# A DLRM tower on one core: three banks taken in turn, and a write of 512 numbers between two gathers

### Which function is being tuned?

```python
e = jnp.stack([tbl_0[ids[:, 0]], ..., tbl_25[ids[:, 25]]], axis=1)          # 2048 x 26 x 128
combined = jnp.concatenate([dense_features[:, None, :], e], axis=1)         # 2048 x 27 x 128
interactions = jnp.einsum('bnd,bmd->bnm', combined, combined)[:, triu_i, triu_j]   # 351 pairs
z = jnp.concatenate([dense_features, interactions], axis=1)
h = jnp.concatenate([z, r_dense_features], axis=1)                          # 2048 x 607
h = jnp.maximum(h @ W_top1 + b_top1, 0.0)                                   # 512
h = jnp.maximum(h @ W_top2 + b_top2, 0.0)                                   # 256
y = h @ W_top3
```

### What does the change do?

The transposed groups of rows and the fetched items, which had two banks and one bank to themselves, share three banks in the order in which TensorE makes them, and each waits until what stood in its bank three turns earlier has been copied out. The banks stay three in number. The copies on ScalarE and VectorE read from the bank of their turn, and the loops over passes on these two engines are written out. The unread write has 512 numbers in each of 64 partitions instead of 448. The filler transposes at the end go to other banks, unchanged in number.

```diff
-        unread = y_wide[64:P, 0:448]
+        unread = y_wide[64:P]
...
-        vec_ps = [ps(f"vec_ps{k}", [P, 512]) for k in range(2)]
-        dots_ps = ps("dots_ps", [P, QS, SLOT])
         late_ps = ps("late_ps", [P, 2, 512])
         row_ps = late_ps[:, 0]
         row_of = {LONG: row_ps[:, 0:LONG], SHORT: row_ps[:, LONG:LONG + SHORT]}
-        fetch_ps = late_ps[:, 1, 0:R]
+        turn_ps = [late_ps[:, 1], *(ps(f"turn_ps{k}", [P, 512])[:] for k in range(2))]
+        dots_ps = ps("dots_ps", [P, QS, SLOT])
...
+        turns = []
+        for k in range(X):
+            turns.append(("item", 0, k))
+            if k in FIRST_TURNS:
+                turns.append(("rows", 0, FIRST_TURNS.index(k)))
+        for n in range(ROUNDS - 1):
+            if n:
+                turns += [("rows", 2 * n, 0), ("rows", 2 * n, 1), ("item", n + 1, 0)]
+                turns += [("rows", 2 * n, k) for k in range(2, NG)]
+                turns += [("item", n + 1, 1), ("item", n + 1, 2), *(("rows", 2 * n + 1, k) for k in range(NG))]
+            else:
+                turns += [("item", 1, 0), ("item", 1, 1), ("rows", 1, 0), ("rows", 1, 1), ("item", 1, 2)]
+                turns += [("rows", 1, k) for k in range(2, NG)]
+            turns += [("item", n + 1, k) for k in range(3, X)]
+        turns += [("rows", 2 * ROUNDS - 2, k) for k in range(NG)] + [("rows", 2 * ROUNDS - 1, k) for k in range(NG)]
+        turn_of = {turn: n for n, turn in enumerate(turns)}
+
+        def bank_of(*turn):
+            return turn_ps[turn_of[turn] % 3]
+
+        def taken(n):
+            kind, a, k = turns[n]
+            if kind == "item":
+                return fetched, a * X + k + 1
+            kk = a * NG + k
+            return (vecs_by_dve if kk % 2 else vecs_by_act), kk // 2 + 1
...
             def transpose_rows(i, v, ks):
-                    freed = vecs_by_dve if kk % 2 else vecs_by_act
-                    pe.wait_ge(freed, i * (2 * NG) + kk // 2 + 1)
+                    if turn_of["rows", i * 4 + v, k] >= 3:
+                        pe.wait_ge(*taken(turn_of["rows", i * 4 + v, k] - 3))
+                    bank = bank_of("rows", i * 4 + v, k)
                     for n, s in enumerate(group):
-                        last = pe.transpose(vec_ps[kk % 2][:, n * P:(n + 1) * P], rows[u][:, s, :], ident[:])
+                        last = pe.transpose(bank[:, n * P:(n + 1) * P], rows[u][:, s, :], ident[:])
...
             def fetch(i, r, k):
+                turn = turn_of["item", i * 2 + r + 1, k]
+                bank = turn_ps[turn % 3][:, 0:R]
...
-                    if h == 0 and not (static(items) and items == 0):
-                        pe.wait_ge(fetched, items)
+                    if h == 0 and turn >= 3:
+                        pe.wait_ge(*taken(turn - 3))
...
-                            last = pe.matmul(fetch_ps, part[0:KP, T0[k] + t, :], ...
+                            last = pe.matmul(bank, part[0:KP, T0[k] + t, :], ...
```

More of the change, by code:

```diff
@@ L224, in ids_count @@
             return i * (2 * (X // NB) * 16) + (first_loads(k % NB) + r * (X // NB) + k // NB + 1) * 16
+        turns = []
[14 more added lines that the diff above has]
+        turn_of = {turn: n for n, turn in enumerate(turns)}
+        assert len(turn_of) == len(turns) == ROUNDS * (X + 2 * NG)
+        def bank_of(*turn):
[6 more added lines that the diff above has]
+            return (vecs_by_dve if kk % 2 else vecs_by_act), kk // 2 + 1
         def passes(eng, step, last_step):
@@ L228, in passes, with written_out @@
             with eng.Fori(0, PASSES - 1) as i:
+                step((i, 1), (i, 0))
+                step((i + 1, 0), (i, 1))
+            last_step(PASSES - 1)
+        def written_out(step, last_step):
+            step((0, 0), None)
+            for i in range(PASSES - 1):
                 step((i, 1), (i, 0))
@@ L396, in transpose_rows @@
                     group = groups[k]
-                    kk = v * NG + k
                     n_gathers = len([s for s in group if ORDER[s]])
@@ L413, in dots @@
                 if u == 0:
-                    end = (v + 1) * NG
-                    pe.wait_ge(vecs_by_act, i * (2 * NG) + (end + 1) // 2 + 1)
-                    pe.wait_ge(vecs_by_dve, i * (2 * NG) + end // 2 + 1)
+                    end = (i * 4 + v + 1) * NG
+                    pe.wait_ge(vecs_by_act, (end + 1) // 2)
+                    pe.wait_ge(vecs_by_dve, end // 2)
                     if v % 2 == 0:
@@ L436, in fetch @@
             def fetch(i, r, k):
-                items, before = items_made(i, r, k), halves_made(i, r, k)
+                before = halves_made(i, r, k)
+                turn = turn_of["item", i * 2 + r + 1, k]
+                bank = turn_ps[turn % 3][:, 0:R]
                 for h, (a, n) in enumerate(PARTS[k]):
                     pe.wait_ge(compared, before + h + 1)
-                    if h == 0 and not (static(items) and items == 0):
-                        pe.wait_ge(fetched, items)
+                    if h == 0 and turn >= 3:
+                        pe.wait_ge(*taken(turn - 3))
                     for t in range(a, a + n):
                         for part in (t_hi, t_lo):
-                            last = pe.matmul(fetch_ps, part[0:KP, T0[k] + t, :], part_buffer(k, h)[0:KP, t - a, :],
+                            last = pe.matmul(bank, part[0:KP, T0[k] + t, :], part_buffer(k, h)[0:KP, t - a, :],
                                              start=(t == 0 and part is t_hi),
@@ L550, in last_step @@
                 layer2(i, 0, 0)
-                stay_busy(late_ps[:, 1], 14)
+                stay_busy(row_ps, 14)
                 transpose_rows(i, 3, (3,))
                 layer2(i, 0, 1)
-                stay_busy(late_ps[:, 1], 4)
+                stay_busy(row_ps, 4)
                 transpose_rows(i, 3, (4,))
@@ L559, in last_step @@
                 layer3(i, 0)
-                stay_busy(vec_ps[0], 20)
+                stay_busy(turn_ps[1], 20)
                 layer1(i, 1, *range(M1))
@@ L565, in last_step @@
                 layer3(i, 1)
[L568 to L572, removed]
+            written_out(step, last_step)
         def copy_vecs(eng, copy, i, v, k, done):
-            kk = v * NG + k
             a, n = groups[k][0], len(groups[k])
-            eng.wait_ge(transposed, i * (4 * NG) + groups_of(0) + kk + 1)
+            eng.wait_ge(transposed, groups_of(i * 4 + v) + k + 1)
             copy(vecs[v // 2][:, v % 2, :, a:a + n],
-                 vec_ps[kk % 2][:, 0:n * P].rearrange("p (f b) -> p b f", f=n)).then_inc(done, 1)
+                 bank_of("rows", i * 4 + v, k)[:, 0:n * P].rearrange("p (f b) -> p b f", f=n)).then_inc(done, 1)
         def products_of(q, a, n, place=dots_ps):
@@ L598, in copy_fetched @@
                     nc.scalar.copy(vecs[(r + 1) % 2][:, :, :, NR + k],
-                                   fetch_ps.rearrange("p (t b) -> p t b", t=2)).then_inc(fetched, 1)
-            act.sem_inc(vecs_by_act, 1)
+                                   bank_of("item", i * 2 + r + 1, k)[:, 0:R].rearrange("p (t b) -> p t b", t=2)).then_inc(fetched, 1)
             def split(n):
@@ L610, in take_vectors @@
                 for k in ks:
-                    assert (v * NG + k) % 2 == 0
+                    assert ((i * 4 + v) * NG + k) % 2 == 0
                     copy_vecs(act, nc.scalar.copy, i, v, k, vecs_by_act)
@@ L718, in last_step @@
                 rectify2(i, 1, 0, 1)
-            passes(act, step, last_step)
+            written_out(step, last_step)
         @block.vector
@@ L744, in compare @@
                         ALU.is_equal).then_inc(compared, 1)
-            dve.sem_inc(vecs_by_dve, 1)
             dve.wait_ge(rows_counted, 2)
@@ L779, in take_vectors @@
                 for k in ks:
-                    assert (v * NG + k) % 2 == 1
+                    assert ((i * 4 + v) * NG + k) % 2 == 1
                     copy_vecs(dve, dve.tensor_copy, i, v, k, vecs_by_dve)
@@ L874, in last_step @@
                 keep_y(i, 1)
-            passes(dve, step, last_step)
+            written_out(step, last_step)
 TABLES = [f"tbl_{f}" for f in range(26)]
```

### Where does the old version spend its time?

How to read it: one execution, slowest core, us unless ns; L and a number is a source line. 1 busy time by engine, 2 the same in 40 slices (tenths; PEclk the granted TensorE clock), 3 DMA queues, 4 the chain that set the end, 5 groups by cost and what they waited for, 6 DMA issues and landing times.

```text
span 477.8 us, 12263 instructions
## 1 busy us (share of the span) xinstructions
PE 418.1 (88%) x4198; PEld 390.1 (82%) x4198; DVE 338.4 (71%) x777; ACT 215.0 (45%) x719; POOL 401.7 (84%) x553
## 2 busy tenths in 40 slices
PE   0377786889999999999999979999899969998896
PEld 0276786879998998989998979899898959988785
DVE  3679788697588758876887757876878746855260
ACT  1154353454545355535553453535454453536251
POOL 7999998998998989899899898989989898898400
PEclk9999897899999999999999988999999997999999
DMA  7974325223222323223232313232222222211100
GB/s 183 239 196 127 80 59 149 69 60 80 56 68 68 82 63 66 66 68 79 61 73 61 77 47 73 61 83 64 61 73 61 70 54 67 67 51 41 27 3 0
DMA packets 25407, 36.24 MB, mean 76 GB/s; under 512 B 8043, under 2 KB 19111, under 8 KB 25350
## 3 DMA queue, kind: packets, MB, share of 16 engines
q0 software_dynamic: 8704, 17.84, 16.8%
q1 hardware_dynamic: 16646, 17.66, 13.5%
HBM read 35.47 MB, written 0.01 MB: 74 GB/s over the span
## 4 chain that ended last, share of the span: by engine, by line
POOL 65%; issue 27%; PE 3%; ACT 2%; POOLq 1%; DMA 1%; DVE 0%; ACTq 0%; DVEq 0%
POOL rows L372 36%; POOL y_wide L361 28%; PE mlp_ps L468 2%; ACT inter L624 1%; POOLq L360 1%; PE mlp_ps L477 1%; DMA rows<-in_tbl,idx_sb 1%; PE dots_ps L431 0%; DVE inter L789 0%; DMA idx_sb<-in_ids 0%; PE mlp_ps L484 0%; ACT x_hi L633 0%; ACT h_sb L640 0%; ACT h_sb L647 0%; PE vec_ps L407 0%
## 5 line engine op out<-in xcount | busy, mean ns | idle before, releaser
L372 POOL DMA_INDIRECT rows<-in_tbl,idx_sb x272 | 267.7, 984 | 45.6 <-POOL y_wide L361 43.8
L445 PE MATMUL late_ps<-onehot,t_hi 125*128 125x256 f32 x592 | 159.3, 305 | 33.7 <-DVE t_lo L754 20.8
L740 DVE TENSOR_TENSOR onehot<-ids_sb,late_ps 125x1024 fp32r<-125x1024 int32 (+2 forms) x154 | 165.6, 1133 | 10.0 <-DMA ids_sb<-in_ids_by_round 6.4
L789 DVE COPY_PREDICATED inter<-mask,dots_ps 27x48 f32<-27x48 int32 x496 | 103.0, 208 | 73.9 <-ACT inter L624 55.5
L445 PEld LDWEIGHTS late_ps<-onehot,t_hi 125*128 125x128 f32 x592 | 118.6, 200 | 43.4 <-DVE t_lo L754 27.9
L445 PE MATMUL late_ps<-onehot,t_lo 125*128 125x256 f32 x592 | 151.7, 292 | 0.0
L624 ACT COPY inter<-dots_ps 27x64 f32<-27x64 f32 x496 | 98.9, 199 | 79.3 <-PE dots_ps L431 61.6
L361 POOL MEMSET y_wide<- 64x448 f32 x272 | 133.8, 492 | 0.2
L431 PE MATMUL dots_ps<-vecs 128*64 128x54 f32 x1984 | 118.9, 226 | 1.5 <-ACT vecs L598 0.9
L431 PEld LDWEIGHTS dots_ps<-vecs 128*64 128x64 f32 x1984 | 114.9, 140 | 6.2 <-issue 2.8
L445 PEld LDWEIGHTS late_ps<-onehot,t_lo 125*128 125x128 f32 x592 | 119.2, 201 | 0.2
(11 more groups left out here) (43 smaller groups left out, 190.9 us busy)
## 6 DMA issues: line engine op xcount, KB each, us to landing
ids_sb<-in_ids_by_round SPq DMA_DIRECT2D x68, 125.0 KB
rows<-in_tbl,idx_sb POOLq DMA_INDIRECT x272
vecs<-in_tbl SPq DMA_DIRECT2D x8, 448.0 KB
rows<-in_r_dense_features SPq DMA_DIRECT2D x16, 64.0 KB
h_sb<-in_W_top_laid SPq DMA_DIRECT2D x2, 512.0 KB
vecs<-in_tbl SPq DMA_DIRECT2D x1, 560.0 KB
w_sb<-in_W_top SPq DMA_DIRECT2D x1, 512.0 KB
w_sb<-in_ids_by_round SPq DMA_DIRECT2D x1, 500.0 KB
```

Of the source, the lines that this page charges most:

```text
L372: nc.gpsimd.indirect_dma_start(out=rows[v % 2][:, s, :], out_offset=None, in_=tables[f - 1][:, :], in_offset=bass.IndirectOffsetOnAxis(ap= ...
L445: last = pe.matmul(fetch_ps, part[0:KP, T0[k] + t, :], part_buffer(k, h)[0:KP, t - a, :], start=(t == 0 and part is t_hi), stop=(t == KT[k ...
L740: dve.tensor_tensor(part_buffer(k, h)[0:KP, 0:n], home.rearrange("p (o r) -> p o r", o=1).to_broadcast([KP, n, R]), row_of[KT[k]][0:KP, a: ...
L789: dve.copy_predicated(inter_of(u, q, g, a, n), mask[g * 32:g * 32 + N, a:a + n].rearrange("p (j s) -> p j s", s=1).to_broadcast([N, n, QS] ...
```

### What were the times without the change?

| | us |
|---|---|
| median of 3 runs | 479.65 (477.24 to 480.15) |
| the profiled execution | 479.57 |
| its span | 477.8 |
| PE busy in it | 418.1 (88%) |
| POOL busy | 401.7 (84%) |
| PEld busy | 390.1 (82%) |
| DVE busy | 338.4 (71%) |
| ACT busy | 215.0 (45%) |

### What was expected?

The prediction took GpSimd's gathers, with the writes between them, to bound the kernel. It summed 479.65 + 16.2 for the longer write - 3 absorbed by gathers = 492.9, say 493 us, range 487 to 499.

### Faster or slower?

The kernel now needs 2.8% more time.

| | before | after |
|---|---|---|
| median of 10 runs, us | 478.77 (477.24 to 480.15) | 492.14 (490.90 to 493.73) |
| the profiled execution, us | 479.57 | 491.98 |
| its span, us | 477.8 | 490.3 |
| GpSimd's unread writes, busy us | 133.8 | 148.7 |
| GpSimd's gathers, busy us | 267.7 | 265.2 |

The changed kernel is slower: ratio 1.0276, 95% interval 1.0257 to 1.0296, or 13.4 us. The ratios here leave out disturbed runs. The experiments ran later, runs 1 to 4 on one chip and runs 5 and 6 on another, and there the unchanged kernel took 488 to 490 us instead of 478.8; each is told with the time of the kernel before on its own chip. Which chip the pair above ran on is not on record, so that nothing here tells a difference of the chips from one of the occasion.

The account below looks back on a forecast made before the run.

Parts of the forecast that it names:

- GpSimd's chain of gather and write sets the time: GpSimd: gathers and the writes between them bound the kernel until the last gather starts at 446.87 us.
- 64 more numbers cost 60 ns, 16.2 us over 272 writes: GpSimd's unread write: at 0.93 ns a number, the longer write lies wholly on the path and adds 16.2 us.
- 3 us of the gathers' waiting comes back: GpSimd's gathers: of 9.3 us mean excess over the median, the longer pause absorbs 3 us.
- The new banks count for nothing, since TensorE then waits for rows: TensorE: bank waits of 11.7 and 6.7 us go, but gathers come no sooner; nothing counted.
- The strongest way to the other side: GpSimd and TensorE: write only fills gather waiting, 18.4 us of bank waits leave the path, 476 us; no separate chance.
- A falling clock may add some us near the end: TensorE: slower gathers leave it idle more often; a lower granted clock near the end adds some us.

Follow-up runs that it names:

- runs 1 to 4: Three banks with 448 numbers: 477.99 us; old banks with 512: 492.02 us; old banks with 384: 571.38 us; three banks with 384: 546.05 us.
- runs 5 and 6: Three banks, writes of 384 plus two more behind each tile's last gather: 507.27, 508.31, 527.16 and 533.35 us; the kernel before, unchanged: 491.66 us.

### Why was the prediction right?

The prediction said 493 us, range 487 to 499, and 492.14 was measured. The main cause is the longer write between two of GpSimd's gathers, which paced the kernel before and after (65% and 66% of the chain of waits that ended last are GpSimd's): with the longer write alone the kernel took 492.0 us, the same as the whole change, and with the write taken back and the new banks kept it took 478.0 us, as the kernel before did in the main comparison (478.8). Both of these were measured on another occasion than the main comparison, on a chip where the kernel before took 488.2 us; why it was slower there is open.

- *GpSimd's chain of gather and write sets the time.* Right. The last gather starts 12.3 us later (446.87 to 459.17) and the span grew by 12.5; what comes behind it kept its length (30.9 and 31.1 us).
- *64 more numbers cost 60 ns, 16.2 us over 272 writes.* A little too much: the mean write went from 492 to 547 ns, 55 ns, 14.9 us in all. The price per number had been drawn from one write of 128 numbers (194 ns), which covered 128 partitions, and those of 448 in 64 partitions; from 448 to 512 it is 0.86 ns.
- *3 us of the gathers' waiting comes back.* Measured 2.5 us (267.7 to 265.2). The 3 us were a guess at a third of the gathers' 9.3 us above their shortest time. The typical gather gave nothing back: its median was 950 ns before and 953 after. The errors of the two terms (1.3 and 0.5 us) cancel in part: 13.2 us were forecast, 12.5 stand between the two traces and 13.4 between the medians. That the total comes out within 1 us is partly luck, for the sum also began at 479.65 us, the median of three executions, where that of ten was 478.77.
- *The new banks count for nothing, since TensorE then waits for rows.* Right for this pair and not beyond it. TensorE's wait for the copy of a fetched item fell from 11.7 to 2.0 us, and its wait for gathered rows rose from 9.6 to 28.5. With writes of 512 numbers old and new banks took 492.0 and 492.1 us. But on a chip where the kernel before took 488.2 us, the new banks with 448 numbers took 478.0. In the trace of the kernel before from another such chip (491.7 us) the chain that ended last ran through TensorE for 44%, not through GpSimd: there TensorE was the one that was late.
- *The strongest way to the other side*, a write that only fills time in which the gather would wait anyway, did not come: the median gather stayed at 950 to 953 ns. The prediction gave 476 us for this case; that time does not follow from its terms, since 18.4 us of bank waits off the path would leave 461.
- *A falling clock may add some us near the end.* The mean granted clock did fall, from 0.971 to 0.944, but the stretch behind the last gather grew by only 0.2 us.

Two neighbouring rows of GpSimd after the change show the new period, 1.66 us from one gather to the next; before it was 1.60.

```profile
300.62 0.95 POOL L410 DMA_INDIRECT rows<-in_tbl,idx_sb  x1 [0.16 <-POOL y_wide L399]
301.57 0.54 POOL L399 MEMSET y_wide<- 64x512 f32 x1
302.28 0.95 POOL L410 DMA_INDIRECT rows<-in_tbl,idx_sb  x1 [0.16 <-POOL y_wide L399]
```

The Trainium skill, in "Perfetto Trace Analysis", section "GPSIMD Engine Instruction", advises to treat the reported duration of a GpSimd instruction as unreliable and to time such instructions by the spacing of their starts. Here the two agree: the spacing grew by about 0.06 us, the reported write by 0.055.

What the prediction did not see is what the unread write is for. It treated it as plain cost, and for 448 against 512 numbers in the main comparison that is what it was. It is not in general: with 384 numbers the kernel took 571 us with the old banks and 546 with the new, when the same arithmetic gave 466 to 469. On the chip where the kernel before took 488.2 us the longer write cost only 3.8 us (492.0). With 512 numbers ScalarE's waits for late dot products were 1.4 us there; the kernel before on such a chip has 38.2 us of them. That the longer write pays for itself in part by taking these waits away fits, but is argued and not shown.

### What carries over to other kernels?

Where one engine paces the kernel without a gap, price a change by its instructions' durations times their count, and expect relief on the other engines to turn into waits for the pacing one. A pause between GpSimd's gathers that looks useless should be varied on the chip in both directions, and on more than one chip, before it is called a cost: here 54 ns less of it cost 68 us with the new banks and 83 with the old, against the same banks with 448 numbers on the same chip, and 54 to 55 ns more cost 4 us with the old banks on that chip and 13 for the whole change in the main comparison. A structure that takes waits away (three banks in turn) is worth something only where those waits are on the path: nothing where the gathers bound the kernel (492.0 and 492.1 us), 10 us where they did not (488.2 to 478.0) and 25 us with the write of 384 numbers (571.4 to 546.1).

### What did the runs show of the hardware?

**A gather outlasts its row in the profile.** The row says 0.95 us. The first data packet of a gather begins 1.66 us after the gather's start, in the median from 100 us of the span on, in each of the traces (1.655 to 1.665), whatever the write's length. The spacing of the starts was 1.55 us with 384 numbers, 1.60 with 448 and 1.66 with 512: with 384 and 448 a gather's first packet comes 0.11 and 0.06 us behind the start of the next gather, with 512 the two coincide to 0.01 us. The Trainium skill, in "Perfetto Trace Analysis", section "DMA Instruction — SWDGE (GPSIMD)", says that the profiled end of such an instruction is when the last descriptor has been made and not when the data has moved. The trace agrees that data comes later than the row's end, here with its very first packet 0.71 us behind it; the page lets a DMA engine begin even before that end, which no gather in steady state did here.

**The trace leaves out semaphore updates in part of each gather.** The recorded updates of the semaphores that TensorE, VectorE and ScalarE raise, between 100 and 440 us of the span, are counted here by the time since the last gather's start, in bins of 0.2 us. The last two rows take VectorE and ScalarE alone, and set their recorded updates beside the ends of the instructions that raise them:

```
us after start              0.0  0.2  0.4  0.6  0.8  1.0  1.2  1.4  1.6
updates, before             126   87   85  125   13    3  103  212    5
updates, after              152  123  118   90   12    2   99  190   62
updates, 384, new banks     102   51   61   88    7    1   57  152   10
before, two engines          92   66   58   95   13    2   70  134    3
ends of instructions there  144  151  132  147  132  155  152  136    6
```

Between 0.8 and 1.2 us after a gather's start only 1 to 3% of the recorded updates fall, in all eight traces. This is a gap in the record and no pause of the engines: of VectorE's and ScalarE's instructions that raise a semaphore 20 to 25% end in that time, VectorE is released from 23 to 66% of its waits in it, and each update of these two engines that is recorded lies within 0.02 us of its instruction's end. Of their updates 38 to 52% are missing from a trace, most of all in that time.

**TensorE's completions come late when the gathers follow closely.** The waits of ScalarE without a named releaser are all waits for TensorE, those of the copy into `inter` for the dot products; the update of the semaphore comes over 1.5 us behind the last matmul recorded for it. Set side by side (TensorE's updates over 1 us behind the modelled end of their matmul, between 100 and 440 us; these waits of the copy into `inter`; the time of that execution; on the first chip the kernel before took 488.2 us, on the second 489.7):

| write, banks, session | late updates | waits, us | time, us |
|---|---|---|---|
| 512, new, the changed kernel | 0% | 0 | 492.0 |
| 512, old, first chip | 2% | 1.4 | 491.9 |
| 448, old, main comparison | 4% | 1.4 | 479.6 |
| 448, new, first chip | 34% | 34.9 | 479.3 |
| 448, old, second chip | 25% | 38.2 | 491.7 |
| 384, old, first chip | 43% | 76.3 | 570.4 |
| 384, new, first chip | 49% | 113.2 | 544.2 |
| 384 and a rest behind each tile, new, second chip | 43% | 86.8 | 533.4 |

Late completions go with close spacing of the gathers, but the time does not follow them alone: with the new banks 448 numbers took 479 us with 34.9 us of such waits, and 384 numbers have more of them than with the old banks in a kernel that is 26 us faster. As the ends of matmuls are modelled, the trace does not tell whether the matmuls themselves or only their completions are late, and by what the gathers act on TensorE is open. Also open is why the same kernel with 448 numbers took 478.8 us in the main comparison and 488.2 and 489.7 us on the two chips of the experiments; lengths between 384 and 448 numbers were not tried.
